# Finding the column where the warping path leaves each row: two minimum scans per wave on 64 partitions, or one running-maximum scan per two waves on 128, over codes summed by TensorE

**Profile.** One profiled execution on the slowest core, in us unless ns is written; L12 is line 12 of the kernel. 1 busy time (PEld: TensorE's weight loads), 2 busy tenths in 40 slices (PEclk: granted clock), 3 DMA queues, 4 the chain that ended last, 5 costly groups with the idle time before them and its releaser, 6 DMA issues.

```text
span 190.0 us, 2934 instructions; the slowest of 8 cores (186.1 to 190.0 us)
## 1 busy us (share of the span) xinstructions
PE 118.4 (62%) x938; PEld 92.3 (49%) x938; DVE 119.2 (63%) x460; ACT 72.4 (38%) x172; POOL 75.7 (40%) x167
## 2 busy tenths in 40 slices
PE   6489987887986788232233256545113336799993
PEld 2045774776975547222232245444011113399993
DVE  1424387522248447999999999984774444486553
ACT  3112353245361647676667766663000000122220
POOL 7820000996013514765566566659970000100000
PEclk9955599999999999755555555555555555769999
DMA  5989950000000000420000000000000000000000
GB/s 160 70 232 237 292 213 3 2 0 0 3 2 0 0 5 22 121 49 0 0 0 0 2 3 0 0 2 3 2 0 0 0 0 0 0 0 3 0 3 28
DMA packets 2556, 6.92 MB, mean 36 GB/s; under 512 B 511, under 2 KB 1772, under 8 KB 2284
## 3 DMA queue, kind: packets, MB, share of 16 engines
q1 hardware_dynamic: 2396, 6.47, 13.8%
q10 hardware_dynamic: 144, 0.26, 0.5%
HBM read 5.52 MB, written 1.21 MB: 35 GB/s over the span
## 4 chain that ended last, share of the span: by engine, by line
PE 38%; DVE 37%; issue 12%; ACT 5%; DMA 4%; SPq 1%; POOL 1%; POOLq 0%; DVEq 0%; ACTq 0%
PE PS L1045 35%; DVE PT L884 9%; DVE hit L942 8%; DVE MM L900 5%; DMA SM<-in_small_dram 4%; DVE WS L915 3%; DVE WS L905 2%; ACT QT L482 1%; DVE top L780 1%; PE PS L1145 1%; DVE bst L680 1%; DVE VX L729 1%; DVE XN L687 1%; ACT PT L611 1%; ACT KB L536 0%
## 5 line engine op out<-in xcount | busy, mean ns | idle before, releaser
L1045 PE MATMUL PS<-ident,PT 32*64 32x20 f32 x216 | 16.4, 268 | 23.0 <-DVE PT L884 23.0
L1045 PEld LDWEIGHTS PS<-ident,PT 32*64 32x64 f32 x216 | 14.5, 209 | 24.6 <-DVE WS L905 24.4
L1045 PE MATMUL PS<-idle 128*128 128x512 bf16 x59 | 23.2, 502 | 3.7 <-POOL idle L338 1.5
L942 DVE SCALAR_TENSOR_TENSOR hit<-JH,PS,FT 128x16 f32<-128x16 f32 x39 | 15.1, 387 | 11.9 <-PE PS L1045 11.9
L884 DVE TENSOR_TENSOR_SCAN PT<-SQ,PT,QN 64x64 f32<-64x64 f32 x52 | 21.9, 423 | 0.6 <-ACT SQ L634 0.5
L1045 PE MATMUL PS<-hs,blk 128*128 128x1 f16 x39 | 7.3, 187 | 19.2 <-DVE hit L942 19.2
L458 POOL TENSOR_TENSOR QN<-WS 64x128 f32<-64x128 f32 x27 | 10.6, 392 | 19.7 <-DVE WS L905 19.7
L905 DVE TENSOR_TENSOR_SCAN WS<-MM,WS,DP 64x64 f32<-64x64 f32 x44 | 16.7, 379 | 1.5
L412 POOL TENSOR_SCALAR std<-mv 128x2 f32<-128x2 f32 x5 | 1.2, 231 | 37.9 <-DVE mv L683 37.9
L482 ACT ACTIVATE XNT<-PS 128x256 f32<-128x256 f32 x5 | 1.9, 380 | 36.4 <-PE PS L1393 34.0
L629 ACT ACTIVATE QN<-QN,tiny 64x128 f32<-64x128 f32 x27 | 10.9, 403 | 11.5 <-POOL QN L458 11.5
(11 more groups left out here) (252 smaller groups left out, 313.8 us busy)
## 6 DMA issues: line engine op xcount, KB each, us to landing
MW<-in_moe_dram SPq DMA_DIRECT2D x1, 2048.0 KB, 14.0
MW<-in_moe_dram SPq DMA_DIRECT2D x1, 1028.0 KB, 15.2
cost_skewed<-bigs SPq DMA_DIRECT2D x2, 448.0 KB, 4.9
wi<-in_ffn_dram SPq DMA_DIRECT2D x1, 576.0 KB, 9.3
DP<-cost_skewed SPq DMA_DIRECT2D x1, 416.0 KB, 4.7
AW<-in_attn_dram ACTq DMA_DIRECT2D x1, 258.0 KB, 3.0
X<-in_x_dram SPq DMA_DIRECT2D x2, 128.0 KB, 3.5
CX<-in_ctx_dram SPq DMA_DIRECT2D x1, 243.5 KB, 3.6
```

What stands on the lines that cost most here:

```text
L942: V.scalar_tensor_tensor(hit[:, :, :], JH[:, :, :], came, bc(FT[:, i // RW:i // RW + NB, i % RW, i // RW].unsqueeze(2), [P, NB, 2]), ALU.i ...
L1045: return nc.tensor.matmul(o, l, r, start=start, stop=stop, **kw)
```

**Timings so far.**

| | us |
|---|---|
| device time, median of 3 | 192.37 (191.91 to 192.45) |
| profiled execution, slowest core (core 5) | span 190.0 |
| spans of the eight cores | 186.1 to 190.0 |
| busy: PE / DVE / ACT / POOL | 118.4 / 119.2 / 72.4 / 75.7 |
| first instruction of wave 0 (L900) | starts at 70.60 |
| last wave's last scan (L905) | starts at 125.64, takes 0.34 |
| GpSimd idle after its constants, before L412 at 51.87 | 5.77 |
| the column bounds are turned round after the 39 steps (L1380) | from 158.31 |
| granted clock of TensorE in the 27 waves (page part 2) | about 0.5 of full speed |

**Task.**

```python
def _dtw_cost(D):                       # R[i,j] = D[i,j] + min(up, left, diagonal)
    ...
    r = d_ij + jnp.minimum(jnp.minimum(up, left), diag)
    ...
def _backtrack(R, T1, T2):              # from the last cell: smallest of diagonal, up, left
    ...
def _align_one(small, large):
    D = _pairwise_euclidean(small, large)
    R = _dtw_cost(D)
    i_idx, j_idx, valid = _backtrack(R, T_small, T_large)
    expanded = jnp.zeros((T_large, d), dtype=small.dtype).at[j_idx].add(small[i_idx] * valid[:, None])
    return expanded
...
x = x + attention(layernorm(x), ctx, ctx, mask, ...)
x = x + ffn(layernorm(x), ...)
x = x + vmap(_align_one)(ctx, layernorm(x))
x = x + mixture_of_experts(layernorm(x), ...)
```

**Modification.** The two differences and their signs are now formed for two waves in one instruction, into float16 tiles US and LS. The column numbers, the sign of the first difference and the second sign times FAR are summed by five float16 matmuls in PSUM (`codes`), with the two rows of a partition set one under the other on 128 partitions. One scan of running maximum, 128 columns wide on 128 partitions, reads that sum and leaves float16 FX; it stands in every odd wave, after the first of its row scans. The GpSimd subtraction from J4, the ScalarE Relu, and the two 64-column scans in each wave are gone. `ways_T` takes float16 with the constant SEL, two matmuls per wave, and runs four waves behind. CSQ now shares the memory of FT.

```diff
+    OUT_LAG = 5
...
-    FAR = 32.0 * SL
+    FAR = 16.0 * SL
+    PAIRS = [(k, min(2, NS - k)) for k in range(0, NS, 2)]
+    VB = (5, 7)
+    BESTB = 4
...
-        MM = sb("MM", [HB, NM, RW, CB])
-
-        WAY = SQ[0:HB, :].rearrange("p (a r n) -> p a r n", a=NM, r=RW)
-        AT = QN[0:HB, :].rearrange("p (a r n) -> p a r n", a=NM, r=RW)
-        FX = PT[0:HB, :, :, :].rearrange("p h c t -> p (h c t)")[:, 3 * SL:3 * SL + RW * (1 + W)].rearrange("p (r n) -> p r n", r=RW)
-        J4 = sb("J4", [HB, W])
+        MM = sb("MM", [HB, RW, NM * CB])
+
+        LD = SQ[0:HB, :].rearrange("p (a r n) -> p a r n", a=2, r=RW)
+        UD = QN[0:HB, :].rearrange("p (a r n) -> p a r n", a=2, r=RW)
+        US, LS = (sb(n, [HB, 2, RW, 2 * CB], F16) for n in ("US", "LS"))
+        FX = sb("FX", [P, 1 + W], F16)
+        JR, JL = sb("JR", [2, W], F16), sb("JL", [2, P], F16)
+        jtmp = DP[0:2, 0, :]
+        NEG, FARI = sb("NEG", [HB, HB], F16), sb("FARI", [HB, HB], F16)
+        SEL = sb("SEL", [P, 5 * NI], F16)
...
-            for h in range(2):
-                step.link(G.iota(J4[32 * h:32 * (h + 1), :], pattern=[[4, W]], base=0, channel_multiplier=-4 * CB,
-                                 allow_small_or_imprecise_dtypes=True))
+            step.link(G.iota(jtmp[0:1, :], pattern=[[4, W]], base=0, channel_multiplier=0, allow_small_or_imprecise_dtypes=True))
+            step.link(G.memset(JR[:, :], 1.0))
+            step.link(G.tensor_copy(JR[0:1, :], jtmp[0:1, :]))
+            step.link(G.iota(jtmp[:, 0:P], pattern=[[0, P // 32], [-4 * CB, 32]], base=-int(FAR), channel_multiplier=0,
+                             allow_small_or_imprecise_dtypes=True))
+            step.link(G.tensor_copy(JL[:, :], jtmp[:, 0:P]))
+            step.link(G.memset(JL[0:1, :], 1.0))
+            step.link(G.tensor_scalar(NEG[:, :], ident[0:HB, 0:HB], -1.0, None, ALU.mult))
+            step.link(G.tensor_scalar(FARI[:, :], ident[0:HB, 0:HB], FAR, None, ALU.mult))
+
+            for n, c in enumerate((0, HB, 32, HB + 31)):
+                step.link(G.tensor_copy(SEL[:, n * NI:(n + 1) * NI], ident[:, c:c + NI]))
+            step.link(G.memset(SEL[:, 3 * NI:3 * NI + 1], 0.0))
+            G.memset(SEL[:, 4 * NI:5 * NI], 0.0).then_inc(c_path, 1)
...
-            def where(k):
-                at = k * CB
-                pool.wait_ge(sign_ok, k + 1)
-                G.tensor_tensor(AT[:, k % NM, :, :], bc(J4[:, at:at + CB].unsqueeze(1), [HB, RW, CB]), AT[:, k % NM, :, :],
-                                ALU.subtract).then_inc(way_ok, 1)
-
-            for k in range(NS):
-                at = k * CB
-                if k:
-                    where(k - 1)
-                pool.wait_ge(sum_ok, k + 1)
-                if k >= NM:
-                    pool.wait_ge(f_ok, k - NM + 1)
-                G.tensor_tensor(AT[:, k % NM, :, :], WS[:, 0:RW, at + 1:at + 1 + CB], WS[:, 0:RW, at:at + CB], ALU.subtract).then_inc(
-                    up_ok, 1)
-                G.tensor_tensor(WAY[:, k % NM, :, :], WS[:, 1:RW + 1, at:at + CB], MM[:, k % NM, :, :], ALU.subtract).then_inc(along_ok, 1)
-            where(NS - 1)
-
-            pool.wait_ge(f_ok, NS)
+            for b, (k, n) in enumerate(PAIRS):
+                at, m = k * CB, k % NM * CB
+                pool.wait_ge(sum_ok, k + n)
+                if b >= 2:
+                    pool.wait_ge(sign_ok, b - 1)
+                G.tensor_tensor(UD[:, b % 2, :, 0:n * CB], WS[:, 0:RW, at + 1:at + 1 + n * CB], WS[:, 0:RW, at:at + n * CB],
+                                ALU.subtract).then_inc(up_ok, 1)
+                if b >= 2:
+                    pool.wait_ge(left_ok, b - 1)
+                G.tensor_tensor(LD[:, b % 2, :, 0:n * CB], WS[:, 1:RW + 1, at:at + n * CB], MM[:, :, m:m + n * CB],
+                                ALU.subtract).then_inc(along_ok, 1)
+
+            pool.wait_ge(f_ok, len(PAIRS))
...
-            def sign(k):
-
-                act.wait_ge(up_ok, k + 1)
-                nc.scalar.activation(AT[:, k % NM, :, :], AT[:, k % NM, :, :], ACT.Sign, bias=tiny[:, :]).then_inc(sign_ok, 1)
-
-                act.wait_ge(along_ok, k + 1)
-                nc.scalar.activation(WAY[:, k % NM, :, :], WAY[:, k % NM, :, :], ACT.Sign, bias=level[:, :]).then_inc(leave_ok, 1)
-                act.wait_ge(leave_ok, k + 1)
-                nc.scalar.activation(WAY[:, k % NM, :, :], WAY[:, k % NM, :, :], ACT.Relu, scale=FAR).then_inc(left_ok, 1)
+            def signs(b):
+
+                nw = PAIRS[b][1] * CB
+                act.wait_ge(up_ok, b + 1)
+                if b >= 2:
+                    act.wait_ge(v_ps2, b - 1)
+                nc.scalar.activation(US[:, b % 2, :, 0:nw], UD[:, b % 2, :, 0:nw], ACT.Sign, bias=tiny[:, :]).then_inc(sign_ok, 1)
+                act.wait_ge(along_ok, b + 1)
+                nc.scalar.activation(LS[:, b % 2, :, 0:nw], LD[:, b % 2, :, 0:nw], ACT.Sign, bias=level[:, :]).then_inc(left_ok, 1)
...
-                if w >= 1:
-                    sign(w - 1)
+                if w % 2 == 0 and w >= 2:
+                    signs(w // 2 - 1)
...
-                if w >= FB_W + LAG and (w - LAG) % FB_W == 0:
-                    ways_out((w - LAG) // FB_W - 1)
+                if w >= FB_W + OUT_LAG and (w - OUT_LAG) % FB_W == 0:
+                    ways_out((w - OUT_LAG) // FB_W - 1)
...
-            sign(NS - 1)
-            for n in range((NS - 1 - LAG) // FB_W, -(-NS // FB_W)):
+            signs(len(PAIRS) - 1)
+            for n in range((NS - 1 - OUT_LAG) // FB_W, -(-NS // FB_W)):
...
+            dve.wait_ge(c_walk, 1)
+
+            def last_left(b):
+
+                at, nw = PAIRS[b][0] * CB, PAIRS[b][1] * CB
+                dve.wait_ge(v_ps2, b + 1)
+                if b:
+                    dve.wait_ge(f_ok, b)
+                V.tensor_tensor_scan(FX[:, 1 + at:1 + at + nw], PS[:, VB[b % 2], 0:nw], BS[:, 0, 0:nw],
+                                     FX[:, at:at + 1] if b else 0.0, ALU.max, ALU.max).then_inc(f_ok, 1)
...
-                at, m, b = k * CB, MM[:, k % NM, :, :], k - LAG
+                at, m = k * CB, MM[:, :, k % NM * CB:(k % NM + 1) * CB]
...
-                    dve.wait_ge(way_ok, k - NM + 1)
+                    dve.wait_ge(along_ok, (k - NM) // 2 + 1)
...
-                        last_left(b, 0)
+                        if k % 2 == 1 and k > LAG:
+                            last_left((k - LAG) // 2)
...
-                last_left(b, 1)
...
-            for k in range(NS - LAG, NS - 1):
-                for r in range(RW):
-                    last_left(k, r)
...
-                last_left(NS - 1, r)
+            last_left(len(PAIRS) - 2)
...
+            last_left(len(PAIRS) - 1)
...
+            pe.wait_ge(c_path, 1)
+
+            def codes(b):
+
+                k, n = PAIRS[b]
+                nw = n * CB
+                if b >= 2:
+                    pe.wait_ge(f_ok, b - 1)
+                mm(PS[:, VB[b % 2], 0:nw], JL[:, :], JR[:, k * CB:k * CB + nw], stop=False, skip_group_check=True)
+                pe.wait_ge(sign_ok, b + 1)
+                for r in range(RW):
+                    mm(PS[r * HB:(r + 1) * HB, VB[b % 2], 0:nw], NEG[:, :], US[:, b % 2, r, 0:nw], start=False, stop=False,
+                       skip_group_check=True)
+                pe.wait_ge(left_ok, b + 1)
+                for r in range(RW):
+                    ins = mm(PS[r * HB:(r + 1) * HB, VB[b % 2], 0:nw], FARI[:, :], LS[:, b % 2, r, 0:nw], start=False,
+                             skip_group_check=True)
+                ins.then_inc(v_ps2, 1)
+
             def ways_T(w):
-                pe.wait_ge(f_ok, w + 1)
+                pe.wait_ge(f_ok, w // 2 + 1)
                 c = slice(1 + w * CB, 1 + (w + 1) * CB)
-                def turn(g, r, to, row, first):
-                    mm(PS[g * HP:(g + 1) * HP, TB[to // FB_W], (to % FB_W * RW + row) * NI:(to % FB_W * RW + row + 1) * NI],
-                       FX[32 * g:32 * (g + 1), r, c], ident[32 * g:32 * (g + 1), first:first + NI])
+                def turn(g, to, row, n, first):
+                    a = (to % FB_W * RW + row) * NI
+                    return mm(PS[g * HP:(g + 1) * HP, TB[to // FB_W], a:a + n * NI], FX[:, c], SEL[:, first * NI:(first + n) * NI])
                 if w == 0:
-                    turn(1, 0, 0, 0, 2 * 32)
-                turn(0, 0, w, 0, 0)
-                turn(0, 1, w, 1, 0)
-                if w + 1 < NS:
-                    turn(1, 1, w + 1, 0, 31)
-                ins = mm(PS[HP:P, TB[w // FB_W], (w % FB_W * RW + 1) * NI:(w % FB_W * RW + 2) * NI], FX[32:64, 0, c], ident[32:64, 32:32 + NI])
+                    turn(1, 0, 0, 1, 4)
+                turn(0, w, 0, 2, 0)
+                if w + 1 == NS:
+                    ins = turn(1, w, 1, 1, 2)
+                elif (w + 1) % FB_W == 0:
+                    turn(1, w + 1, 0, 1, 3)
+                    ins = turn(1, w, 1, 1, 2)
+                else:
+                    ins = turn(1, w, 1, 2, 2)
...
```

(34 more changed lines are left out.)

**Effect.** Run time went down by 1.5%.

The change made the kernel faster by 1.5%: 189.57 us (median of 4 runs, 189.15 to 189.71) against 192.41 us beside it (median of 4, 191.91 to 193.69), a ratio of 0.985 (95% interval 0.981 to 0.990). The time ahead of wave 0 differs by up to 3 us between the cores of one execution (before: 67.64 to 70.92), so the work is compared stretch by stretch.

| stretch | before, us (8 cores) | after, us (8 cores) | core 5 |
|---|---|---|---|
| the 27 waves, first minimum to end of last row scan | 55.28 to 55.38 | 52.99 to 53.17 | 55.38 to 53.17: -2.21 |
| end of last row scan to first of the 39 steps | 5.23 to 5.24 | 4.66 to 4.68 | 5.24 to 4.67: -0.57 |
| the 39 steps, to the transposes behind them | 27.08 to 27.09 | 27.38 to 27.41 | 27.09 to 27.39: +0.30 |

A forecast was written before the change was run, and what follows sets the result against it. VectorE was taken to bound the 27 waves. Savings of 2.8 us (eight pairs) and 1 (first waves), less 1.2 (late pairs) and 0.8 (before the 39 steps), made 1.8 us saved: 190.5 us, range 187.3 to 194.0.

The forecast's parts named there:

- Those scans cost 0.53 us a wave, 1.06 a pair: VectorE in the waves: two last-left scans cost 0.53 us, from wave 1 without them (1.55 us) against wave 23 (2.08).
- A pair would take about 3.5 us ahead of any wait, with the wide scan 0.35 to 0.5 dearer than none: VectorE, pair of waves: removing narrow scans and adding one wide PSUM scan (0.35 to 0.5 us) gives 3.5 instead of 4.15.
- The feed makes 2.5 us, VectorE comes after 2.3: 0.3 us of waiting a pair, so 3.8 us: After a pair's last row scan: differences, sign and matmuls delay the wide scan; 0.35 us saved a pair, 2.8 over eight.
- The first waves give 1 us more, until the costs arrive by DMA: Start of the waves: a further 1 us saved until the skewed costs have to arrive by DMA.
- From wave 19 on the reversed copy stands behind ScalarE's signs and delays the codes by over 1 us; three pairs lose about 0.4 us each, 1.2: Late waves: TensorE wants ScalarE's reversed copy before summing the codes, so the feed grows over 1 us; 1.2 us lost.
- The longer feed and seven matmuls add about 0.8 us before the 39 steps: Between last row scan and the 39 steps: longer feed and the last blocks' seven matmuls add about 0.8 us.
- The steps stay as they are: The 39 steps, and the expert stage too: no change in time.
- GpSimd's constants fit into an idle stretch of 5.8 us: GpSimd: the constants added by the change fit into an idle stretch of 5.8 us.
- Over 1 us of waiting in each of twelve pairs, 195 us (the other side): Waves, strongest way to the other side: feed of 3.5 us in every pair, time 195 us; slower was given 0.22.

**Why the prediction came near the time and missed the mechanism.**

The kernel went from 192.4 to 189.6 us, where 190.5 was forecast. That the forecast came so near is in good part luck: steps that were wrong by up to 1.4 us offset each other. **The main cause of the measured gain:** VectorE bounds the 27 waves, and a pair of them shrank from 4.15 to 3.87 us, by 0.28, which is the sum of three terms:

- one wide column scan in place of four narrow ones: -0.23 us (3.52 against 3.29 us a pair, with GpSimd's work cut to one column in both kernels);
- the GpSimd subtraction that is gone, and had held up one of the narrow scans in each wave: -0.50 us (the kernel before with it cut to one column has a pair of 3.65 us, and took 186.1 us in all);
- the two GpSimd differences, merged for two waves, which now hold up VectorE for 0.58 us a pair where they had cost 0.13: +0.45 us.

The pair was measured after each step of a chain (4.15, 3.65, 3.52, 3.29, 3.87 us); in another order the single terms could come out otherwise. The second and the third nearly cancel, so that the net gain of a pair is about what the scans alone are worth. Eleven pairs make 3.1 us. The first five waves give 1.0 more (9.93 to 8.94 us from the first minimum to wave 5's), and four late pairs lose 2.0 against 3.87 us, which leaves about the 2.2 us measured in the waves; the stretch before the 39 steps gives another 0.57, and the steps take back 0.30.

The price of GpSimd's work beside VectorE, per pair of waves, all from measured pairs:

| kernel | pair, us | of it held up by GpSimd |
|---|---|---|
| before | 4.15 | 0.63 |
| before, subtraction from J4 cut to one column | 3.65 | 0.13 |
| before, all three GpSimd operations cut to one column | 3.52 | 0 |
| after | 3.87 | 0.58 |
| after, differences formed wave by wave | 3.52 | 0.23 |
| after, differences cut to one column | 3.29 | 0 |

Point by point:

- **Those scans cost 0.53 us a wave, 1.06 a pair. Wrong.** The step took the difference between an early wave without column scans (1.55 us) and a mid-walk wave with two (2.08) for the price of the scans. With GpSimd's work cut away the wave with two scans takes 1.76 us, so the scans cost 0.23 to 0.24 a wave. The rest was GpSimd: its subtraction started together with the first narrow scan, which then took 0.57 us instead of 0.32. The early wave had no such subtraction beside it, only the two differences, which held its first minimum for 0.03 us (0.25 instead of 0.22) and its row scan, which reads its costs from PSUM, not at all (0.34).
- **A pair would take about 3.5 us ahead of any wait, with the wide scan 0.35 to 0.5 dearer than none. The scan was over-priced, the rest under-priced.** The wide scan adds 0.23 us (odd wave 1.76, even wave 1.53 without GpSimd work). But the even wave took 2.11, since two GpSimd differences of 256 elements lay over its minimum and its row scan (0.47 and 0.68 us instead of 0.22 and 0.34).
- **The feed makes 2.5 us, VectorE comes after 2.3: 0.3 us of waiting a pair, so 3.8 us. Near the measured 3.87 with a reason that was wrong.** Its own terms (two differences of 0.72, a sign of 0.5, 0.4 for two matmuls) add up to 2.34 us and not 2.5, and no row stood behind the 0.4. Until wave 18 the scan never waited. In a mid-walk pair the differences and signs took 1.9 us after the pair's last row scan, as priced (85.71 to 87.59). The code matmuls then started only at 87.87, when the even wave's last row scan had ended, and were through by 88.51, after 2.8 us. VectorE came after 2.9 us (88.63), as GpSimd had held it up by 0.58. A wait for results that was not there stood in for a hold-up that was.
- **The first waves give 1 us more, until the costs arrive by DMA. Right.** 1.0 us, with a wait of 0.53 us for the skewed costs at wave 5, which the kernel before did not have.
- **From wave 19 on the reversed copy stands behind ScalarE's signs and delays the codes by over 1 us; three pairs lose about 0.4 us each, 1.2. TensorE's order was the cause, the signs were not.** The copy was released by the row scan, and ScalarE had been idle for 0.27 us ahead of it. The codes started 0.57 us after the row scan in the first late pair, behind four boundary matmuls and no copy, and 0.64 us in the others, instead of 0.06. With the code matmuls put ahead of all of these the waves took 51.1 instead of 53.1 us. The forecast's sum sets these pairs against those before (eight pairs save, three lose). Counted so, four late pairs of 4.29 to 4.39 us lost 0.9 us against 4.15 us each, not 1.2; against 3.87 us, the other pairs of the same kernel, they lost 2.0.
- **The longer feed and seven matmuls add about 0.8 us before the 39 steps. Wrong in sign.** That stretch shrank from 5.24 to 4.67 us. The last wave's scans had stood ahead of the reduction that finds the meeting point; now its scan runs beside a TensorE transpose, and the reduction starts 1.79 instead of 2.34 us after the last row scan. The feed of the last wave is off the path.
- **The steps stay as they are. Off by 0.30 us.** No instruction of theirs changed. What did, as read from the traces and not from a run of its own, is how they fall beside a GpSimd addition of 128x256 (0.72 us): before, it stretched the first step's instruction to 0.47 us; after, the third's to 0.75, where an undisturbed one takes 0.24.
- **GpSimd's constants fit into an idle stretch of 5.8 us. Right.** 1.06 us of it was left.
- **Over 1 us of waiting in each of twelve pairs, 195 us (the other side). Did not come.** Four pairs waited, 0.43 us at most.
- In the forecast's own terms, the undisturbed pairs saved 2.0 us and not 2.8 (seven of 0.28, not eight of 0.35), the late pairs lost 0.9 and not 1.2, the stretch before the 39 steps gave 0.57 instead of taking 0.8, and the steps took 0.30. That is 0.6 us more than forecast; the rest of the miss of 0.9 lies in stretches that vary between cores.

The Trainium skill, page "SBUF — State Buffer", section "Who interferes with whom", states that a VectorE instruction with two SBUF inputs contends with a GpSimd instruction that reads SBUF, and one with at most one such input, outside certain modes, does not. Its section "Summary: rules for kernel authors" adds that the second to come is blocked until the first is through. The traces agree: the minimum and the row scan, both with two SBUF inputs, ended within 0.15 us after the GpSimd difference they met (0.47 for 0.22 us, 0.68 for 0.34), and the shuffle, with one input, took 0.22 us with a difference beside it. Had the prediction started from that rule, it would have looked in the rows for the GpSimd instruction beside each VectorE one.

**What to carry to other kernels.**

On the engine that bounds a stretch, read the length of an unchanged instruction in different places before pricing a new one: if the same scan takes 0.32 us in one slot and 0.57 in another, 0.25 us of it belongs to whatever runs beside it. Merging instructions on an off-path engine is not free: two GpSimd differences for two waves at once cost VectorE 0.58 us a pair, the same columns in four smaller instructions 0.23, and the kernel fell to 185.8 us with them. When a producer's results come just in time, look at what its in-order engine does first: the five code matmuls, moved ahead of the matmuls for the rows where the halves meet, won 2.0 us in the waves.

**What the runs showed of the hardware.**

- A VectorE step of the walk back (`hit`, 128x16, two SBUF inputs) takes 0.24 us alone and 0.93 us when a GpSimd subtraction of 128x512 (about 1.26 us) is running; eight such steps in either kernel take 1.22 instead of 0.53 us each, 5.5 us in all. That is a larger sum than the whole change; a kernel with this work moved was not tried.
- On VectorE a step to another group of partitions costs a hold: a scan of partitions 64 to 127 behind one of 0 to 63 started 0.37 us after its forerunner instead of 0.27, and the shuffle back 0.40 instead of 0.25. Four scans of a quarter each made the kernel 8.7 us slower than one scan over all 128 partitions (198.3 against 189.6 us), and these holds are 0.72 of the 0.93 us that a pair of waves rose by.
- A running-maximum scan of 128x128 from PSUM into float16 takes 0.46 us and lets the next instruction start after 0.37 us; a scan of 64x64 takes 0.32 to 0.34 us and lets it start after 0.25 to 0.27. Twice the columns on twice the partitions cost 0.10 to 0.12 us more, with the memory and the types changed as well.
